# Row-scaling kernel: three rows per partition in four buffers, unrolled, with the dot in halves

**Profile.** The page is one execution under the profiler, slowest core; times in us unless marked ns, Lnnn a source line. Parts: engine busy times, 40 slices in busy tenths (PEclk is TensorE's granted clock), DMA queues, the critical chain, the costliest instruction groups (busy, mean ns, idle before and its releaser), DMA issues.

```text
span 1245.7 us, 1278 instructions
## 1 busy us (share of the span) xinstructions
DVE 1135.5 (91%) x384; ACT 27.2 (2%) x129; POOL 8.6 (1%) x6
## 2 busy tenths in 40 slices
DVE  5999999999898898988989889898898988989984
ACT  0000000000000000000000000000000000000000
POOL 2000000000000000000000000000000000000000
DMA  9999999999999999999999999999999999999998
GB/s 403 421 437 427 435 434 437 426 436 436 435 428 435 436 431 432 434 437 429 434 434 437 426 437 435 437 426 436 436 432 430 435 436 429 435 432 438 430 435 388
DMA packets 18498, 536.93 MB, mean 431 GB/s; under 512 B 2080, under 2 KB 2112, under 8 KB 2112
## 3 DMA queue, kind: packets, MB, share of 16 engines
q1 hardware_dynamic: 9216, 268.44, 50.0%
q10 hardware_dynamic: 9280, 268.47, 49.9%
HBM read 268.47 MB, written 268.44 MB: 431 GB/s over the span
## 4 chain that ended last, share of the span: by engine, by line
another core or an unknown queue 51%; DMA 20%; DVE 15%; issue 11%; SPq 1%; DVEq 0%; ACTq 0%
DMA out_y<-x 12%; DVE products L90 9%; DMA x<-in_r_X 8%; DVE x L97 6%; SPq L60 1%; DVEq L27 0%; SPq L67 0%; DVEq L88 0%; DVEq L116 0%; ACTq L130 0%
## 5 line engine op out<-in xcount | busy, mean ns | idle before, releaser
L90 DVE SCALAR_TENSOR_TENSOR products<-x,alphas_all 128x4096 f32<-128x4096 f32 x128 | 570.1, 4454 | 93.5 <-DMA x<-in_r_X 91.3
L97 DVE SCALAR_TENSOR_TENSOR x<-x,gain,bias_all 128x4096 f32<-128x4096 f32 x128 | 568.1, 4480 | 0.0
L127 ACT ACTIVATE gain<-dot 128x1 f32<-128x1 f32 x128 | 26.0, 203 | 1191.3 <-DVE products L90 1191.3
L90 DVE DVE_READ_ACCUMULATOR products<-x,alphas_all 128x1 f32 x128 | 18.1, 141 | 0.0
L78 POOL PARTITION_BROADCAST alphas_all<-x x1 | 4.3, 4294 | 7.9 <-DMA x<-in_L_rec_alphas 7.9
L81 POOL PARTITION_BROADCAST bias_all<-x x1 | 4.3, 4297 | 0.0
L127 ACT ACT_TABLE_LOAD x1 | 1.3, 1283 | 2.0 <-issue 2.0
L159 POOL MEMSET const-bfloat16-1.0<- 128x1 bf16 x1 | 0.1, 101 | 0.0
L159 POOL MEMSET const-uint8-127<- 128x1 uint8 x1 | 0.1, 101 | 0.0
L159 POOL MEMSET const-float32-0.0<- 128x1 f32 x1 | 0.1, 98 | 0.2 <-issue 0.2
L159 POOL MEMSET const-float32-1.0<- 128x1 f32 x1 | 0.1, 98 | 0.0
## 6 DMA issues: line engine op xcount, KB each, us to landing
x<-in_r_X SPq DMA_DIRECT2D x64, 4096.0 KB, 28.1
out_y<-x ACTq DMA_DIRECT2D x64, 4096.0 KB, 50.2
x<-in_L_rec_alphas ACTq DMA_DIRECT2D x1, 16.0 KB, 7.5
x<-in_L_rec_bias ACTq DMA_DIRECT2D x1, 16.0 KB, 9.9
```

What stands on the lines that cost most here:

```text
L90: nc.vector.scalar_tensor_tensor(products[:], x[s][:, j * D:(j + 1) * D], 1.0, alphas_all[:], ALU.mult, ALU.mult, accum_out=dot[:, k:k + 1 ...
L97: nc.vector.scalar_tensor_tensor(row, row, gain[:, k:k + 1], bias_all[:], ALU.mult, ALU.add).then_inc(scaled, 1)
L127: nc.scalar.activation(gain[:, k:k + 1], dot[:, k:k + 1], ACT.Copy, bias=1.0).then_inc(gain_ready, 1)
```

**Old kernel.**

| | before |
|---|---|
| time, median of 3 runs | 1247.53 us (1247.28 to 1247.71) |
| the profiled execution's own time | 1247.54 us |
| its span, first to last instruction | 1245.7 us |
| DVE busy | 1135.5 us, 91% of the span |
| ACT busy | 27.2 us, 2% |
| HBM read, written | 268.47 MB, 268.44 MB |
| first DVE dot starts | 13.75 us |
| first store issued | 34.37 us |
| last load lands, last store issued | 1211.23 us, 1229.05 us |
| store, median from issue to landing | 50.2 us |
| load, median from issue to landing | 28.1 us |

**Task.**

```python
# X: (16384, 4096) fp32, alphas and bias: (4096,) fp32
xa = X @ alphas
val = X * xa[:, None]
y = val + bias + X          # = X * (1 + xa) + bias
```

**Change tried.** A block has 384 rows, three to a partition (48 KB), in four buffers: 42 such blocks and a last one of two rows to a partition. Block 0 is loaded by three transfers, one for each row of the partitions. The dot is made in two halves of 2048 elements (256 instead of 128 operations), and one short VectorE operation for each block forms `gain = (half0 + 1) + half1`, where ScalarE did it for each row. All dots of a block come ahead of its scalings. `bias_all` moves to PSUM (a ScalarE copy puts it there) and `products` to SBUF. A small transfer writes 16 pieces of 64 bytes of `out` early; the first store waits for it. All loops are written out. The pool for dynamic DMA is set to 4096 bytes.

```diff
--- before.py
+++ after.py
@@ -11,18 +11,28 @@
 
     P = 128
     ROWS, D = X.shape
-    R = 2
+    R = 3
+    H = 2
+    HALF = D // H
     BLOCKS = ROWS // (P * R)
-    SLOTS = 5
-    ROUNDS = BLOCKS // SLOTS
-    TAIL = BLOCKS - ROUNDS * SLOTS
+    LAST_R = ROWS // P - BLOCKS * R
+    SLOTS = 4
     PIECES = 16
     PIECE = D // PIECES
+    TOUCH = 16
 
-    x_blocks = X.rearrange("(t p r) d -> t p (r d)", p=P, r=R)
-    out_blocks = out.rearrange("(t p r) d -> t p (r d)", p=P, r=R)
+    SPLIT = BLOCKS * P * R
+    x_blocks = X[0:SPLIT, :].rearrange("(t p r) d -> t p (r d)", p=P, r=R)
+    out_blocks = out[0:SPLIT, :].rearrange("(t p r) d -> t p (r d)", p=P, r=R)
+
+    x_last = X[SPLIT:ROWS, :].rearrange("(p r) d -> p (r d)", p=P)
+    out_last = out[SPLIT:ROWS, :].rearrange("(p r) d -> p (r d)", p=P)
     alphas_dram = alphas.rearrange("(o k d) -> o k d", o=1, k=PIECES)
     bias_dram = bias.rearrange("(o k d) -> o k d", o=1, k=PIECES)
+
+
+    x_touch = X[0:PIECES * 8 * R, 0:TOUCH].rearrange("(a r) d -> a r d", a=PIECES)[:, 0, :]
+    out_touch = out[0:PIECES * 8 * R, 0:TOUCH].rearrange("(a r) d -> a r d", a=PIECES)[:, 0, :]
 
     with ExitStack() as ctx:
         def sb(name, shape):
@@ -33,44 +43,54 @@
 
         x = [sb(f"x{s}", [P, R * D]) for s in range(SLOTS)]
         alphas_all = sb("alphas_all", [P, D])
-        bias_all = sb("bias_all", [P, D])
-        dot = sb("dot", [P, SLOTS * R])
+        products = sb("products", [P, HALF])
+        dot = [sb(f"dot_half{h}", [P, SLOTS * R]) for h in range(H)]
         gain = sb("gain", [P, SLOTS * R])
-        products = ctx.enter_context(nc.psum_tensor("products", [P, D], fp32))
+        bias_all = ctx.enter_context(nc.psum_tensor("bias_all", [P, D], fp32))
 
 
         STAGE = SLOTS - 1
-        staged = x[STAGE][0:1, :].rearrange("p (k c d) -> p k c d", c=2, d=PIECE)
+        staged = x[STAGE][0:1, 0:2 * D].rearrange("p (k c d) -> p k c d", c=2, d=PIECE)
+        bias_passing = x[STAGE][:, 2 * D:3 * D]
 
         alphas_staged = sem("alphas_staged")
         bias_staged = sem("bias_staged")
         alphas_spread = sem("alphas_spread")
         bias_spread = sem("bias_spread")
+        bias_placed = sem("bias_placed")
+        out_touched = sem("out_touched")
+        first_loaded = [sem(f"first{j}_loaded") for j in range(R)]
         x_loaded = [sem(f"x{s}_loaded") for s in range(SLOTS)]
         x_stored = [sem(f"x{s}_stored") for s in range(SLOTS)]
         dot_done = sem("dot_done")
-        gain_ready = sem("gain_ready")
+        gains_ready = sem("gains_ready")
         scaled = sem("scaled")
+
+        def rows_of(b):
+            return R if b < BLOCKS else LAST_R
+
+
+        def loaded_at(b):
+            return (b // SLOTS + (0 if b % SLOTS == 0 else 1)) * 16
 
         block = ctx.enter_context(nc.Block())
 
         @block.sync
         def _(sp):
-            def load(b, s):
+            for j in range(R):
+                c = slice(j * D, (j + 1) * D)
+                sp.dma_start(x[0][:, c], x_blocks[0][:, c]).then_inc(first_loaded[j], 16)
+            for b in range(1, BLOCKS):
+                s, before = b % SLOTS, b // SLOTS
+                if b == STAGE:
+                    sp.wait_ge(alphas_spread, 1)
+                    sp.wait_ge(bias_placed, 1)
+                if before > 0:
+                    sp.wait_ge(x_stored[s], before * 16)
                 sp.dma_start(x[s][:], x_blocks[b]).then_inc(x_loaded[s], 16)
-
-            for s in range(STAGE):
-                load(s, s)
-            sp.wait_ge(alphas_spread, 1)
-            sp.wait_ge(bias_spread, 1)
-            load(STAGE, STAGE)
-            with sp.Fori(1, ROUNDS) as r:
-                for s in range(SLOTS):
-                    sp.wait_ge(x_stored[s], r * 16)
-                    load(r * SLOTS + s, s)
-            for s in range(TAIL):
-                sp.wait_ge(x_stored[s], ROUNDS * 16)
-                load(ROUNDS * SLOTS + s, s)
+            s, before = BLOCKS % SLOTS, BLOCKS // SLOTS
+            sp.wait_ge(x_stored[s], before * 16)
+            sp.dma_start(x[s][:, 0:LAST_R * D], x_last).then_inc(x_loaded[s], 16)
 
         @block.gpsimd
         def _(pool):
@@ -78,18 +98,17 @@
             nc.gpsimd.partition_broadcast(alphas_all[:].rearrange("p (k d) -> p k d", d=PIECE), staged[:, :, 0, :],
                                           channels=P).then_inc(alphas_spread, 1)
             pool.wait_ge(bias_staged, 16)
-            nc.gpsimd.partition_broadcast(bias_all[:].rearrange("p (k d) -> p k d", d=PIECE), staged[:, :, 1, :],
+            nc.gpsimd.partition_broadcast(bias_passing.rearrange("p (k d) -> p k d", d=PIECE), staged[:, :, 1, :],
                                           channels=P).then_inc(bias_spread, 1)
 
         @block.vector
         def _(dve):
-            def take_dot(s, j, before):
-                if before is not None:
-                    dve.wait_ge(dot_done, before)
+            def half_dot(s, j, h):
                 k = s * R + j
-                nc.vector.scalar_tensor_tensor(products[:], x[s][:, j * D:(j + 1) * D], 1.0, alphas_all[:],
-                                               ALU.mult, ALU.mult,
-                                               accum_out=dot[:, k:k + 1]).then_inc(dot_done, 1)
+                c = slice(j * D + h * HALF, j * D + (h + 1) * HALF)
+                nc.vector.scalar_tensor_tensor(products[:], x[s][:, c], 1.0, alphas_all[:, h * HALF:(h + 1) * HALF],
+                                               ALU.mult, ALU.mult, accum_out=dot[h][:, k:k + 1]
+                                               ).then_inc(dot_done, 1)
 
             def scale(s, j):
                 k = s * R + j
@@ -97,57 +116,47 @@
                 nc.vector.scalar_tensor_tensor(row, row, gain[:, k:k + 1], bias_all[:], ALU.mult, ALU.add
                                                ).then_inc(scaled, 1)
 
-            def rows(first, s, fresh=False):
-                take_dot(s, 0, None if fresh else first)
-                if fresh:
-                    dve.wait_ge(bias_spread, 1)
-                for j in range(R):
-                    if j < R - 1:
-                        take_dot(s, j + 1, first + j + 1)
-                    dve.wait_ge(gain_ready, first + j + 1)
+
+            dve.wait_ge(alphas_spread, 1)
+            for b in range(BLOCKS + 1):
+                s, dots = b % SLOTS, b * R * H
+                if b > 0:
+                    dve.wait_ge(x_loaded[s], loaded_at(b))
+                for j in range(rows_of(b)):
+                    if b == 0:
+                        dve.wait_ge(first_loaded[j], 16)
+                    for h in range(H):
+                        if j + h > 0:
+                            dve.wait_ge(dot_done, dots + j * H + h)
+                        half_dot(s, j, h)
+                k = slice(s * R, s * R + rows_of(b))
+                dve.wait_ge(dot_done, dots + rows_of(b) * H)
+                nc.vector.scalar_tensor_tensor(gain[:, k], dot[0][:, k], 1.0, dot[1][:, k], ALU.add, ALU.add
+                                               ).then_inc(gains_ready, 1)
+                if b == 0:
+                    dve.wait_ge(bias_placed, 1)
+                dve.wait_ge(gains_ready, b + 1)
+                for j in range(rows_of(b)):
                     scale(s, j)
-
-            dve.wait_ge(x_loaded[0], 16)
-            dve.wait_ge(alphas_spread, 1)
-            rows(0, 0, fresh=True)
-            for s in range(1, SLOTS):
-                dve.wait_ge(x_loaded[s], 16)
-                rows(s * R, s)
-            with dve.Fori(1, ROUNDS) as r:
-                for s in range(SLOTS):
-                    dve.wait_ge(x_loaded[s], r * 16 + 16)
-                    rows(r * (SLOTS * R) + s * R, s)
-            for s in range(TAIL):
-                dve.wait_ge(x_loaded[s], ROUNDS * 16 + 16)
-                rows((ROUNDS * SLOTS + s) * R, s)
 
         @block.scalar
         def _(act):
-            def add_one(k):
-                nc.scalar.activation(gain[:, k:k + 1], dot[:, k:k + 1], ACT.Copy, bias=1.0).then_inc(gain_ready, 1)
-
-            def store(b, s):
-                act.dma_start(out_blocks[b], x[s][:]).then_inc(x_stored[s], 16)
-
             act.dma_start(staged[:, :, 0, :], alphas_dram).then_inc(alphas_staged, 16)
             act.dma_start(staged[:, :, 1, :], bias_dram).then_inc(bias_staged, 16)
 
-            def rows(b, first, s):
-                for j in range(R):
-                    act.wait_ge(dot_done, first + j + 1)
-                    add_one(s * R + j)
-                act.wait_ge(scaled, first + R)
-                store(b, s)
-
-            for s in range(SLOTS):
-                rows(s, s * R, s)
-            with act.Fori(1, ROUNDS) as r:
-                for s in range(SLOTS):
-                    rows(r * SLOTS + s, r * (SLOTS * R) + s * R, s)
-            for s in range(TAIL):
-                rows(ROUNDS * SLOTS + s, (ROUNDS * SLOTS + s) * R, s)
```

(17 more changed lines are left out.)

**After the run.** New time over old: 1.0075, so slower.

| | before | after |
|---|---|---|
| time, median | 1247.62 us (22 runs) | 1258.62 us (22 runs) |
| ratio, with its 95% interval | 1 | 1.0075 (1.0060 to 1.0089) |
| lowest and highest time | 1246.92 and 1261.34 us | 1252.27 and 1263.13 us |
| the profiled execution's own time, its span | 1247.54, 1245.7 us | 1256.0, 1254.0 us |
| DVE busy | 1135.5 us | 1164.5 us |

The change makes the kernel slower, by 11.0 us or 0.88% between the medians; the ratio and its interval weigh all runs. The changed kernel's times are also spread over 11 us: seven lie from 1252.3 to 1253.8 us, ten from 1260.6 to 1263.1 us. The kernel before has long times too, but only four of 22 (1254.56 to 1261.34 us); its other 18 lie under 1249 us.

A forecast was written before the change was run, and what follows sets the result against it. The prediction took the DMA engines to bound the kernel, at share 1.00 and 433 GB/s. From 1247.5 us it took 2.4 us for fewer packets and 0.8 us for the early touch: 1244.3 us, range 1238 to 1250.

The forecast's parts named there:

- The saving by fewer packets: All block transfers: 64 loads and 64 stores become 45 and 43, about a third of packets go; half of 4.8 us, 2.4 us.
- The early small write to the output: Stretch of the first store, 400 GB/s against 433: if the early touch of `out` mends it, 0.8 us saved.
- VectorE hidden: VectorE's rows: 9.28 us each, 27.8 us a block against 29.1 us of transfers; its chain ends at 1218 us, hidden.
- The queues stay filled: DMA queues: four buffers of three rows hold two rows more than five of two, so they stay filled.
- The slower case: VectorE: halves' waits and instruction fetches bring a row to 9.6 us or more; it bounds, end 1259 us; slower, chance 0.15.

**Why the prediction was wrong.**

The kernel came out slower by 11.0 us at the median (ratio 1.0075, 1.0060 to 1.0089), where 1244.3 us and a slight gain were forecast.

**The step that failed.** The prediction said that the transfer engines bound the kernel, that the change moves the same bytes, and that it can therefore only take away time of the transfers that isn't data. The first half held. The second took the rate of the data as given. A piece is the run of neighbouring bytes that a transfer engine moves as one packet. Three neighbouring rows make pieces of 48 KB, and these ran at 389 GB/s from 45 to 95 us, just behind the first store, against 431 before, with the engines as busy: 4.9 us lost. All four profiled kernels with 48 KB pieces show it (388 to 393 GB/s). With two rows to a partition in six buffers and everything else of the change it was 431 GB/s, and with three neighbouring rows moved in 16 KB pieces at the same addresses of X and out 429.

**The main cause, outright.** The 48 KB pieces of three neighbouring rows slow the transfers. With two rows to a partition, and all else of the change, 8.4 of the 11.0 us go (1258.62 to 1250.20 us, all ten times from 1250.13 to 1250.35). With three rows left as they are and only the pieces cut to 16 KB, 4.1 us go (to 1254.52 us, all four times from 1254.33 to 1255.32), although pieces of 16 KB are slower than those of 32 KB in the long steady stretch, by 3.9 us over the kernel (474.73 against 476.44 MB from 95 to 1195 us). Both put the cost of the 48 KB pieces at some 8 us (8.4, and 4.1 + 3.9 by way of the rates, an estimate).

The loss is more than the 4.9 us of the early stretch. The slow packets don't hit the 16 engines alike, and a block has landed only when the last engine is done: at the store that landed at 107 us the first and the last engine were 7.0 us apart, in the kernel before 2.1 us. The profiled execution of the changed kernel spans 8.3 us more than that of the kernel before; its engines stood idle for about 8.3 us behind 1195 us, against 3.0 us, and these 5.3 us and the 4.9 us, less 1.7 us gained elsewhere, make the difference up. By 900 to 1200 us the engines were 12.1 us apart (2.1 before); what came on top of the 7.0 us came mostly in steps, at the fetches of instructions below. With VectorE's loop put back in the three-row kernel, one execution of 1251.4 us stayed at 5.1 us apart and idled 3.8 us at the end.

Long executions are not all of one kind. One of 1264.8 us, without the early small write to the output, moved 430 GB/s from 200 to 1000 us; one of 1261.6 us, with the last two blocks stored row by row, moved 433, but its engines were 18.9 us apart and idled about 11 us behind 1195 us. The kernel before, with 32 KB pieces, has four long times in 22 as well, and none of them was profiled. What in memory or in the engines makes a 48 KB piece slow, and why mostly near the first stores, no run showed.

**The second cause.** Without loops VectorE's instructions are fetched as the kernel runs: 5 fetches against 2, and 7 in the two-row version. With that version's VectorE loop put back, and nothing else, 1250.20 us became 1247.75, the time of the kernel before. In the trace of the written-out version the drift, the time from the first engine's end of a store to the last one's, grows by 0.8 to 1.0 us at five of its seven fetches (0.9, 1.7, 2.5, 3.4, 4.3, 5.1 us from step to step), and it is one engine that falls behind: at the store that landed at 990 us, 15 engines were done within 1.5 us and the last after 4.3. Up to 1195 us the bytes moved are the same with and without the loop; of the 2.45 us some 2.2 are idle time of the other engines at the end (5.3 against 3.1 us). The prediction named instruction fetches only as something that might slow VectorE; they made one transfer engine late instead, and the end waited for it. The Trainium skill ("Runtime: NRT & Kernel Launch", "Instruction fetch mechanics") calls the cost of crossing from one block of instructions to the next "mostly hidden" and says that kernels prefer full unrolling where possible, since a taken branch breaks the prefetch; where the transfer engines are full, these runs say otherwise, by 2.45 us. In the three-row kernel the spread hides what the fetches cost: four runs with VectorE's loop put back took 1251.44 to 1263.40 us.

**The saving by fewer packets (2.4 us)** was too large, as far as the steady rate shows it, though that is small beside the miss: from 95 to 1195 us the changed kernel moved 476.78 MB, and 476.93 with VectorE's loop, against 476.50 before, which is 0.6 to 1.0 us at 433 GB/s. Its working doesn't follow from its rows either: the gap from 431 to 438 GB/s makes 1230 x 7/438 = 19.7 us and not 14, which is the gap from 433. **The early small write to the output (0.8 us)**: in the two-row version the stretch from 30 to 40 us moved 419 GB/s instead of 400, 0.4 us at most, and its share can't be told from that of the row-wise first load. Leaving this write out of the changed kernel didn't take the slow stretch away (393 GB/s).

**VectorE hidden** was right for the steady stretch: 9.28 us a row were forecast and 9.16 measured, with a wait of 1.5 us for each load. **"The queues stay filled"** was wrong at the end, where the transfer engines fell to shares of 0.55 and 0.09 while VectorE did its last five rows. Yet storing the last two blocks row by row, to fill these gaps, left the time at 1258.74 us and the lowest times where they were; the last row then waited for late engines. **The slower case**, put at 1259 us, met the measured 1258.62 us by luck: it wanted 9.6 us a row on VectorE, which never came.

With 16 KB pieces the three-row kernel took 1254.5 us, 4.3 more than the two-row version. Between the profiled executions it is 3.9 us, and the rate from 95 to 1195 us accounts for that; the engines idled no longer at the end (4.6 against 5.3 us), so VectorE's longer end has no visible part in it. What stays open is the mechanism of the slow pieces, and what made the few long executions of the kernel before.

**What to carry to other kernels.**

Where transfers bound the kernel, a larger piece is not only fewer packets: compare GB/s at equal busy share, stretch by stretch, before trusting the rate of the old size. Look at how far the 16 engines are apart at the end of a transfer, since the slowest one sets every landing; a spread in a kernel's times much wider than its parent's was a sign of it here. And keep the loop of a long steady stretch unless written-out code gains something: here its fetches made one transfer engine late, and the end of the kernel waited for it.

**What was not expected of the hardware.**

Pieces of 48 KB at a time were among the fastest and were the slowest: from 200 to 1000 us they ran at 433 and 434 GB/s in the changed kernel and with VectorE's loop put back (430 in one long execution), against 433 for 32 KB and 432 for 16 KB, and at 388 to 393 behind the first stores, where 32 KB kept 430 to 431 and 16 KB 427 to 429.

A fetch of 8 KB of instructions, whose own packet took 0.31 us, set one transfer engine back by 0.8 to 1.0 us at five of seven fetches of the written-out two-row version, and the setback stayed until the next one (3.4 us at 757 us, 3.3 us at 951 us). In the kernel before, with no fetch between 137 and 1176 us, the drift at a store stayed at 2.1 us.

The Trainium skill ("DMA: Bandwidth & Descriptors", "Rules for kernel authors") asks for 128 partitions and at least 1 MiB to a transfer for full bandwidth; all transfers of blocks here are 2 to 6 MB on 128 partitions, and the piece size within them still moved the time: 4.1 us from 48 to 16 KB pieces with all else the same.
